# Features as max(x+1, min(exp, 1)), a new order of loads, and small steps moved between the engines of a Macaron block

**Trace summary.** The page is one execution under the profiler, slowest core; times in us unless marked ns, Lnnn a source line. Parts: engine busy times, 40 slices in busy tenths (PEclk is TensorE's granted clock), DMA queues, the critical chain, the costliest instruction groups (busy, mean ns, idle before and its releaser), DMA issues.

```text
span 118.5 us, 2817 instructions
## 1 busy us (share of the span) xinstructions
PE 107.8 (91%) x829; PEld 90.0 (76%) x829; DVE 100.8 (85%) x366; ACT 94.6 (80%) x191; POOL 86.3 (73%) x161
## 2 busy tenths in 40 slices
PE   6929697997999999999999999999999999999960
PEld 6929366884956988779887798698687888888860
DVE  0568999899699599998789999999998999995761
ACT  1227689999977979899799638999979999999740
POOL 6147888988998979978993885399991716955660
PEclk9995999999999999999999999999999999999999
DMA  2999000000000000000000000000000000063456
GB/s 61 305 281 250 11 8 0 0 3 0 3 0 6 0 3 0 0 0 6 0 0 0 6 0 3 0 3 6 0 0 0 0 8 3 0 177 94 117 149 177
DMA packets 9679, 4.97 MB, mean 42 GB/s; under 512 B 448, under 2 KB 9664, under 8 KB 9664
## 3 DMA queue, kind: packets, MB, share of 16 engines
q1 hardware_dynamic: 8464, 4.20, 12.5%
q10 hardware_dynamic: 1200, 0.59, 1.8%
HBM read 2.69 MB, written 2.10 MB: 40 GB/s over the span
## 4 chain that ended last, share of the span: by engine, by line
PE 51%; POOL 21%; DVE 8%; issue 7%; DMA 7%; ACT 3%; SPq 1%; POOLq 0%; ACTq 0%
POOL rstd L238 7%; DMA X<-x 7%; PE bank L1073 6%; PE bank L1058 6%; PE bank L1098 5%; PE bank L1042 5%; PE bank L1143 5%; PE bank L1219 5%; PE bank L1118 5%; PE bank L1131 4%; DVE stats L669 3%; PE bank L1196 2%; POOL X L262 2%; POOL X L282 2%; POOL neg_mean L236 2%
## 5 line engine op out<-in xcount | busy, mean ns | idle before, releaser
L400 ACT ACTIVATE xn<-X,shift,rstd 128x128 f32<-128x128 f32 x54 | 24.0, 492 | 4.6 <-POOL shift L240 4.5
L238 POOL TENSOR_TENSOR rstd<-var_eps,minus_half 128x4 f32<-128x4 f32 x24 | 24.5, 1022 | 0.0
L669 DVE BATCH_NORM_STATS2 stats<-X 128x6 f32<-128x128 f32 x96 | 20.5, 276 | 2.9 <-POOL X L282 2.4
L282 POOL TENSOR_TENSOR X<-X,gated 128x512 f32<-128x512 f32 x15 | 19.0, 1277 | 3.9 <-DVE gated L715 3.9
L1058 PE MATMUL bank<-xkT,W 128*128 128x512 f32 x32 | 16.7, 603 | 1.4 <-DVE xkT L704 1.4
L1098 PEld LDWEIGHTS bank<-Wv,kact 128*128 128x128 f32 x128 | 15.6, 192 | 3.0 <-issue 2.4
L1042 PE MATMUL bank<-ident,xn 128*128 128x128 f32 x96 | 14.5, 276 | 3.7 <-ACT xn L400 2.2
L1042 PEld LDWEIGHTS bank<-ident,xn 128*128 128x128 f32 x96 | 11.5, 144 | 7.5 <-issue 7.4
L1073 PEld LDWEIGHTS bank<-W,xrT 128*128 128x128 f32 x128 | 15.6, 192 | 1.9 <-issue 1.3
L1073 PE MATMUL bank<-W,xrT 128*128 128x128 f32 x128 | 16.8, 276 | 0.0
L1098 PE MATMUL bank<-Wv,kact 128*128 128x128 f32 x128 | 16.3, 275 | 0.0
(11 more groups left out here) (77 smaller groups left out, 235.3 us busy)
## 6 DMA issues: line engine op xcount, KB each, us to landing
X<-x SPq DMA_DIRECT2D x8, 256.0 KB, 7.5
out<-X SPq DMA_DIRECT2D x7, 256.0 KB, 2.3
W<-weights ACTq DMA_DIRECT2D x1, 448.0 KB, 5.7
out<-X SPq DMA_DIRECT2D x2, 128.0 KB, 2.2
ROW<-rows ACTq DMA_DIRECT2D x1, 128.0 KB, 6.7
COL<-columns ACTq DMA_DIRECT2D x1, 2.0 KB, 2.8
```

The source lines that it names most:

```text
L238: nc.gpsimd.tensor_tensor(rstd[r][:], var_eps[r][:], minus_half[:], ALU.pow).then_inc(rstd_ready, 1)
L282: nc.gpsimd.tensor_tensor(X[:, u % B], X[:, u % B], gated[u % 2][:], ALU.add).then_inc(x_gated, 1)
L400: done = nc.scalar.activation(xn[r][:, t, :], X[:, c, t, :], ACT.Identity, bias=shift[r][:, t:t + 1], scale=rstd[r][:, t:t + 1])
L669: last = nc.vector.bn_stats(stats[r][:, t, :], X[:, c, t, :])
```

**Starting point.**

| | before |
|---|---|
| median of 3 runs | 120.61 us (119.84 to 121.95) |
| profiled execution | 120.28 us, span 118.5 us |
| mean granted TensorE clock | 0.984 |
| TensorE matmul busy | 107.8 us (91%) |
| VectorE busy | 100.8 us (85%) |
| ScalarE busy | 94.6 us (80%) |
| GpSimd busy | 86.3 us (73%) |
| chain that ended last | PE 51%, POOL 21%, DVE 8%, issue 7%, DMA 7%, ACT 3% |

**Computes.**

```python
# x: (8, 512, 128) fp32; weights 128x128; 16 heads of 8
def _fm(t):
    return jax.nn.elu(t) + 1.0

def attn(x, wq, bq, wk, bk, wv, bv, wo, bo):
    q = _fm((x @ wq + bq).reshape(B, N, H, Dh))
    k = _fm((x @ wk + bk).reshape(B, N, H, Dh))
    v = (x @ wv + bv).reshape(B, N, H, Dh)
    kv = jnp.einsum('bnhd,bnhe->bhde', k, v)
    z = 1.0 / (jnp.einsum('bnhd,bhd->bnh', q, k.sum(axis=1)) + 1e-06)
    scores = jnp.einsum('bnhd,bhde,bnh->bnhe', q, kv, z)
    return scores.reshape(B, N, D) @ wo + bo

def ffn(x, W_r, W_k, W_v, mu_r, mu_k):
    x_prev = jnp.concatenate([jnp.zeros((B, 1, C), x.dtype), x[:, :-1, :]], axis=1)
    xr = mu_r * x + (1.0 - mu_r) * x_prev
    xk = mu_k * x + (1.0 - mu_k) * x_prev
    r = jax.nn.sigmoid(jnp.einsum('btc,dc->btd', xr, W_r))
    k = jnp.einsum('btc,dc->btd', xk, W_k)
    return r * jnp.einsum('btc,dc->btd', jnp.square(jax.nn.relu(k)), W_v)

x = x + 0.5 * ffn(layernorm(x), ...)
x = x + attn(layernorm(x), ...)
x = x + 0.5 * ffn(layernorm(x), ...)
```

**Patch.**

- The features become max(t + 1, min(exp(t), 1)). For k the bias row in PSUM holds bk + 1, ScalarE makes exp(PSUM - 1), and VectorE reads PSUM again for the maximum. For q ScalarE makes relu(-(q + bq)) and then exp of its negative, and VectorE takes the larger of that and q + bq + 1. The matmul that next overwrites the bank waits for VectorE instead of ScalarE.
- var + eps and the shift go from GpSimd to VectorE, and one scaling on GpSimd falls away. The small steps around the key sum and the denominator go from VectorE to ScalarE, as do the setup of a quarter of W_v, of the bv rows and of bv by wo. The stacking of bk goes to GpSimd.
- Of four tiles of a unit GpSimd normalises one (two in the last two units), VectorE one and ScalarE the rest; in unit 0 VectorE takes three and ScalarE one.
- x of unit 0 is loaded in two halves on two queues, the weights in two pieces, and the columns, the rows and the later x behind others.
- Unit 0 is transposed twice, into two banks, and its mix reads the second one. The last unit ends in three parts instead of two.
- All five lists of stages are in a new order; only the starts of those of VectorE and TensorE are shown.

```diff
--- before.py
+++ after.py
@@ -29,7 +29,9 @@
     UNITS = 3 * B
     LAST = UNITS - 1
 
-    POOLED = (1, 10)
+    SHARES = ((0, 3), (1, 1), (1, 1), (1, 1), (2, 1))
...
+            sp.dma_start(X[:, 0, 0:T // 2, :], tiles(x[0])[:, 0:T // 2, :]).then_inc(x_loaded[0], 16)
+            sp.dma_start(X[:, 1], tiles(x[1])).then_inc(x_loaded[1], 16)
+            sp.dma_start(X[:, 2], tiles(x[2])).then_inc(x_loaded[2], 16)
+            sp.dma_start(X[:, 3], tiles(x[3])).then_inc(x_loaded[3], 16)
+            sp.dma_start(X[:, 4], tiles(x[4])).then_inc(x_loaded[4], 16)
+            sp.dma_start(W[:, WQ:, :], w[:, WQ:, :]).then_inc(att_w_loaded, 16)
+            sp.dma_start(ROW[:], rows.partition_broadcast(P)).then_inc(rows_loaded, 16)
+            for c in range(5, B):
                 sp.dma_start(X[:, c], tiles(x[c])).then_inc(x_loaded[c], 16)
             for c in range(B - 1):
                 sp.wait_ge(x_gated, B + c + 1)
                 sp.dma_start(tiles(out[c]), X[:, c]).then_inc(stored, 16)
-            for h in range(2):
-                ts = slice(h * T // 2, (h + 1) * T // 2)
-                sp.wait_ge(last_gated, h + 1)
+            for n, ts in enumerate(LAST_PARTS):
+                sp.wait_ge(last_gated, n + 1)
                 sp.dma_start(tiles(out[B - 1])[:, ts, :], X[:, B - 1, ts, :]).then_inc(stored, 16)
-            sp.wait_ge(stored, 16 * (B + 1))
+            sp.wait_ge(stored, 16 * (B - 1 + len(LAST_PARTS)))
 
         @block.gpsimd
         def _(pool):
...
             def rstd_of(u):
 
                 r = u % 4
-                pool.wait_ge(mean_var_ready, u + 1)
+                pool.wait_ge(var_eps_done, u + 1)
                 if u >= 4:
-                    pool.wait_ge(xn_ready, u - 3)
-                    pool.wait_ge(xn_act_ready, u - 3)
-                nc.gpsimd.tensor_scalar(var_eps[r][:], mean_var[r][:, :, 1], 1.0, LN_EPS, ALU.mult,
-                                        ALU.add).then_inc(var_eps_done, 1)
-                nc.gpsimd.tensor_scalar(neg_mean[r][:], mean_var[r][:, :, 0], -1.0, 0.0, ALU.mult, ALU.add)
-                pool.wait_ge(var_eps_done, u + 1)
+                    pool.wait_ge(shift_ready, u - 3)
+                    if dved(u - 4):
+                        pool.wait_ge(xn_ready, dved(u - 4))
+                    if acted(u - 4):
+                        pool.wait_ge(xn_act_ready, acted(u - 4))
+                    if pooled(u - 4):
+                        pool.wait_ge(xn_pool_ready, pooled(u - 4))
                 nc.gpsimd.tensor_tensor(rstd[r][:], var_eps[r][:], minus_half[:], ALU.pow).then_inc(rstd_ready, 1)
+            @of(unit)
+            def normalize(u):
+                r, c, mine = u % 4, u % B, pool_tiles(u)
+                if not mine:
+                    return
                 pool.wait_ge(rstd_ready, u + 1)
-                nc.gpsimd.tensor_tensor(shift[r][:], neg_mean[r][:], rstd[r][:], ALU.mult).then_inc(shift_ready, 1)
-            @of(lambda u: pooled(u) > pooled(u - 1))
-            def normalize(u):
-                r, c = u % 4, u % B
-                pool.wait_ge(shift_ready, u + 1)
                 if u >= 4:
                     pool.wait_ge(t_ready, u - 3)
+                    if u == 4:
+                        pool.wait_ge(t0_copied, 1)
                     if att(u - 4):
                         pool.wait_ge(gram_ps_ready, atts(u - 4))
-                nc.gpsimd.tensor_scalar(xn[r][:, 0, :], X[:, c, 0, :], rstd[r][:, 0:1], shift[r][:, 0:1],
-                                        ALU.mult, ALU.add).then_inc(xn_pool_ready, 1)
+                for t in mine:
+                    last = nc.gpsimd.tensor_scalar(xn[r][:, t, :], X[:, c, t, :], mean_var[r][:, t, 0:1],
+                                                   rstd[r][:, t:t + 1], ALU.subtract, ALU.mult)
+                last.then_inc(xn_pool_ready, 1)
 
             @of(att)
...
+    def shares(u):
+        return SHARES[0 if u == 0 else 1 if u == 1 else 2 if u < 12 else 3 if u < 22 else 4]
...
 
         @block.scalar
         def _(act):
+            act.dma_start(X[:, 0, T // 2:T, :], tiles(x[0])[:, T // 2:T, :]).then_inc(x_half_loaded, 16)
+            act.dma_start(W[:, W_R:WQ, :], w[:, W_R:WQ, :]).then_inc(ffn_w_loaded, 16)
             act.dma_start(COL[:], columns).then_inc(columns_loaded, 16)
-            act.dma_start(W[:], weights.rearrange("(i p) d -> p i d", p=P)).then_inc(weights_loaded, 16)
-            act.dma_start(ROW[:], rows.partition_broadcast(P)).then_inc(rows_loaded, 16)
...
                     act.wait_ge(kf_ready, n - 2)
-                flat = [r[u % 2][:].rearrange("p t d -> p (t d)") for r in (ek, rk)]
-                nc.scalar.activation(flat[0], bank_k[:], ACT.Exp)
-                nc.scalar.activation(flat[1], bank_k[:], ACT.Relu).then_inc(ek_ready, 1)
+                if n == 1:
+                    act.wait_ge(feature_consts, 4)
+                nc.scalar.activation(ek[u % 2][:].rearrange("p t d -> p (t d)"), bank_k[:], ACT.Exp,
+                                     bias=minus_1[:, 0:1]).then_inc(ek_ready, 1)
 
             @of(att)
             def features_q(u):
@@ -467,8 +537,19 @@
                 act.wait_ge(aq_ready, n)
                 if n > 2:
                     act.wait_ge(qf_ready, n - 2)
-                nc.scalar.activation(eq[u % 2][:], bank_q[:], ACT.Exp, bias=COL[:, BQ:BQ + 1])
-                nc.scalar.activation(rq[u % 2][:], bank_q[:], ACT.Relu, bias=COL[:, BQ:BQ + 1]).then_inc(eq_ready, 1)
+                if n == 1:
+                    act.wait_ge(feature_consts, 4)
+                nc.scalar.activation(neg_q[u % 2][:], bank_q[:], ACT.Relu, bias=neg_bq[:, 0:1],
+                                     scale=-1.0).then_inc(neg_q_done, 1)
+            @of(att)
+            def exp_q(u):
+                n = atts(u)
+                act.wait_ge(neg_q_done, n)
+                if n > 2:
+                    act.wait_ge(qf_ready, n - 2)
+                nc.scalar.activation(eq[u % 2][:], neg_q[u % 2][:], ACT.Exp, scale=-1.0).then_inc(eq_ready, 1)
 
...
+            def spread_ksum(u):
+                n = atts(u)
+                act.wait_ge(ksum_ps_ready, n)
+                if n == 1:
+                    act.wait_ge(masks_made, 4)
+                if n > 2:
+                    act.wait_ge(kvo_ready, n - 2)
+                    act.wait_ge(den_ps_ready, n - 2)
+                nc.scalar.activation(ksum[u % 2][:], bank_d[:, 0:1], ACT.Copy).then_inc(ksum_copied, 1)
+                act.wait_ge(ksum_copied, n)
+                nc.scalar.activation(ksum_head[u % 2][:], head_of[:], ACT.Copy,
+                                     scale=ksum[u % 2][:, 0:1]).then_inc(ksum_ready, 1)
+            @of(att)
+            def take_den(u):
+                n = atts(u)
+                act.wait_ge(den_ps_ready, n)
+                if n == 1:
+                    act.wait_ge(feature_consts, 4)
+                if n > 2:
+                    act.wait_ge(den_back, n - 2)
+                nc.scalar.activation(den[u % 2][:], bank_d[:, P:2 * P], ACT.Identity,
+                                     bias=den_eps[:, 0:1]).then_inc(den_done, 1)
...
             @of(unit)
+            def add_eps(u):
+                r = u % 4
+                dve.wait_ge(mean_var_ready, u + 1)
+                if u >= 4:
+                    dve.wait_ge(rstd_ready, u - 3)
+                nc.vector.tensor_scalar(var_eps[r][:], mean_var[r][:, :, 1], LN_EPS, None,
+                                        ALU.add).then_inc(var_eps_done, 1)
+            @of(unit)
+            def shift_of(u):
+                r = u % 4
+                dve.wait_ge(rstd_ready, u + 1)
+                if u >= 4:
+                    dve.wait_ge(xn_act_ready, acted(u - 4))
+                nc.vector.scalar_tensor_tensor(out=shift[r][:], in0=mean_var[r][:, :, 0], scalar=-1.0, in1=rstd[r][:],
+                                               op0=ALU.mult, op1=ALU.mult).then_inc(shift_ready, 1)
+            @of(unit)
             def normalize(u):
-                r, c = u % 4, u % B
+                r, c, mine = u % 4, u % B, dve_tiles(u)
+                if not mine:
+                    return
                 dve.wait_ge(rstd_ready, u + 1)
                 if u >= 4:
                     dve.wait_ge(t_ready, u - 3)
+                    if u == 4:
+                        dve.wait_ge(t0_copied, 1)
                     if att(u - 4):
                         dve.wait_ge(gram_ps_ready, atts(u - 4))
-                for t in range(pooled(u) - pooled(u - 1), first_act_tile(u)):
+                for t in mine:
                     last = nc.vector.tensor_scalar(xn[r][:, t, :], X[:, c, t, :], mean_var[r][:, t, 0:1],
                                                    rstd[r][:, t:t + 1], ALU.subtract, ALU.mult)
                 last.then_inc(xn_ready, 1)
...
-                nc.vector.scalar_tensor_tensor(out=kf[u % 2][:], in0=ek[u % 2][:], scalar=1.0, in1=rk[u % 2][:],
```

(281 more changed lines are left out.)

532 lines of the change are left out of this document (295 added, 237 removed).

**Outcome.** Change in run time: +3.0%.

| | before | after |
|---|---|---|
| median | 120.31 us (4 runs) | 123.70 us (4 runs) |
| ratio, 95% interval | | 1.0295 (1.0222 to 1.0368) |
| profiled span | 118.5 us | 121.6 us |
| mean granted TensorE clock | 0.984 | 0.958 |
| busy PE / DVE / ACT / POOL, us | 107.8 / 100.8 / 94.6 / 86.3 | 110.4 / 103.5 / 95.7 / 86.8 |

The change made the kernel 3% slower: 3.4 us, where 1.0 us less was forecast. One slow run of the kernel before (121.95 us) counts in its median and not in the ratio.

What follows compares the result with a forecast made beforehand. TensorE was taken as the limit from the first feed-forward matmul to the last; 120.6 + 1.0 (later start) - 1.0 (idle time) - 0.7 (clock) - 0.3 (tail) = 119.6 us, range 116.6 to 122.6.

Steps and rivals of the forecast that it cites:

- TensorE sets the pace in the middle: First to last feed-forward matmul: TensorE is the limit, busy 39.75 of 40 us from 40 to 80; only new waits could show.
- the sum: Whole kernel: 120.6 + 1.0 - 1.0 - 0.7 - 0.3 = 119.6 us, made at the start.
- the longer query chain: Attention: Relu, Exp and maximum one behind the other, about 0.7 us longer in a period of about 5 us.
- Column constants at an estimated 4.8 us: Start: columns issued third land at 4.8 us instead of 3.6, so the first mix starts near 14 us: +1.
- One microsecond of TensorE's 1.4 us of idle time: From 20 to 40 us: statistics of x running further ahead may win back one of TensorE's 1.4 us idle.
- Half of the loss by the reduced clock stays away: TensorE clock, 0.78 from 10 to 15 us: half its cost of about 1.3 us may stay away, -0.7 in total.
- The tail in three parts saves 0.3 us: End of the kernel: the last unit's tail in three parts saves perhaps 0.3 us.
- GpSimd is relieved by about 10 us: GpSimd, mid-kernel: loses scalings and shift, 17 us in all, and takes 16 more normalised tiles of 0.47, 7.5 us.
- The way to be slower that was named: Late constants and TensorE's gap keep the clock low another 3 us, longer query chain opens attention waits: 123.5 us; slower 0.21.
- three gains: Terms of the forecast: idle time won back 1.0, reduced clock 0.7, tail 0.3 us, set against the start's +1.0.

**Why the prediction was wrong.**

The main cause of the slowdown, shown by runs: VectorE's list begins with the wait for the column constants, whose load the change moved from first to third on its queue. They landed at 6.74 us instead of 3.6, the statistics of unit 0 began at 6.94 us instead of 4.02, and everything behind them followed. The late load alone, put into the kernel before, gives 123.84 us (1.0303); taken out of the changed kernel, it leaves 120.78 us (1.0053); and with the load late but the statistics ahead of the wait the changed kernel takes 119.65 us (0.9956). With the columns loaded first the rest of the change, all new orders of stages included, costs half a per cent.

By the traces the last matmul comes 3.15 us later than before, and this adds up from three parts. At a whole clock (reached with 118 warm-up matmuls ahead of the first transpose) the first real matmul comes at 15.27 us instead of 13.74: 1.53. The half clock adds 0.92. From the first real matmul to the last it takes 100.44 us at a whole clock instead of 99.74: 0.70. With the statistics first this stretch is as long, 100.46 us, but begins at 12.38 us: the other new loads and orders had brought the start forward by 1.4 us, and the wait for the columns took that and more.

- **TensorE sets the pace in the middle, so nothing there can gain and only a new wait could show: right, and the sum left the new waits out.** TensorE is busy for 38.98 of the 40 us from 40 to 80 us after, and 39.75 before. It waits 1.02 us for VectorE ahead of 41.33 us; with the columns loaded first it waits as long ahead of 37.84 us, and another 0.54 us ahead of 67.68 us for the reciprocals of the denominator. The kernel before has no wait above 0.29 us after 30 us. Of the 0.70 us by which the stretch from first to last real matmul is longer, 0.4 are the product of bv and wo, which moved into it (0.38 us), and the rest are such waits (TensorE idles for 2.7 us in it instead of 2.4). Whether the longer query chain (Relu 0.68, Exp 0.63, maximum 0.74 us) has a part in the wait for the denominator was not tried.
- **Column constants at an estimated 4.8 us, so the first mix 1 us later: the wait was right, its size was wrong, and this is the first step that failed.** They came into use at 6.74 us, and the first mix came at 14.68 us instead of 12.97: +1.7, where the sum had +1.0. The estimate allowed for the 320 KB ahead on the same queue, but the queue with x ran at the same time: the profile shows 280 to 311 GB/s from 3 to 9 us. In the Trainium skill, "DMA: Bandwidth & Descriptors", section "Queues, rings and completion order", a transfer's semaphore increment lands only after every earlier write of that DMA engine, across its queues. By that rule the 2 KB are reported only after whatever the same DMA engines wrote before, for either queue; the trace agrees (4.9 us from issue to use for the 2 KB issued third, 2.8 us when issued first), but no run parts this rule from plain queueing.
- **One microsecond of TensorE's 1.4 us of idle time from 20 to 40 us won back: the second step that failed.** Even with the statistics ahead of the wait TensorE idles for 1.29 us of these 20, against 1.37 before, and a new wait of 1.02 us stands among them. The middle has no slack that takes up a late start either: a first real matmul 2.89 us later, at a whole clock in both, left the last one 2.87 us later.
- **Half of the loss by the reduced clock stays away: the third step, with the wrong sign.** The sum had 0.7 us of gain. The gap of TensorE grew from 2.19 to 3.66 us, and the half level, which had lasted from about 9 to 12 us, lasted from about 10 to 20. A whole clock made with extra warm-up matmuls gained 0.9 us at the last matmul. The Trainium skill, "TensorE: Matmul & The Clock Gate", section "What's actually happening", describes this gate between 1.2 and 2.4 GHz by recent activity; the trace agrees with the two levels (0.50 and 1.00 granted).
- **The tail in three parts saves 0.3 us: wrong, it saved nothing.** From the last matmul to the end it is 5.02 us before and 4.97 after.
- **GpSimd is relieved by about 10 us: wrong, but off the path.** A normalised tile took 0.81 us there instead of the 0.47 it was priced at, and GpSimd is busy for 86.8 us instead of 86.3.
- **The way to be slower that was named (late constants, a gap of TensorE, a low clock, 123.5 us) is what happened,** but for its last part: the changed kernel shows no new wait in attention. It had been given a chance of 0.21. The sum set three gains against a loss that the lists showed. Rows showed what the gains were to be taken from (the idle time, the low clock), but none showed that they would come; none did, and the loss was larger, so the sum came out on the other side.

**What to carry to other kernels.**

Where one engine is busy to the end, the time is its start plus its work: price every change of the start in full, and do not count on slack to swallow it. The first wait in an engine's list holds all that stands behind it, so put the work whose data lands first ahead of waits for constants, or load the constants first; here 2 KB issued behind large transfers came into use later than these did (6.7 against 5.4 us for the weights ahead of them). Warm-up matmuls kept the clock for certain only where they reached up to the first real work, and they gave back less than an earlier start does. And a small instruction moved to another engine can cost more there than its length: look at what runs beside it.

**What the runs showed of the hardware.**

- On GpSimd the same tile of 128x128 took 0.457 us (median) as multiply and add with rstd and shift, and 0.798 us as subtract and multiply with the mean and rstd. The two forms differ in their operations and in where the scalar operands lie; which of them makes it slow was not tried.
- A VectorE instruction on 128x4 values, usually 0.16 us long (median), took 1.13 us when it ran beside a GpSimd addition of 128x512, and ended with it. The timeline of the kernel after, VectorE and then GpSimd:

```profile
38.32 1.13 DVE L836 TENSOR_SCALAR var_eps<-mean_var 128x4 f32<-128x4 f32 x1
```

```profile
38.15 1.28 POOL L306 TENSOR_TENSOR X<-X,ROW 128x512 f32<-128x512 f32 x1
```

The one ends at 39.45 us and the other at 39.43. The Trainium skill, "SBUF — State Buffer", section "Who interferes with whom", calls the port pair that VectorE and GpSimd share an exclusive lock, held for a whole instruction, and counts VectorE's `tensor_scalar` among the operations that can take it; these two rows agree.

This instruction is one of the small steps that the change moved from GpSimd to VectorE. In the kernel after, VectorE is busy behind it without a gap up to the mix that TensorE waits for:

```profile
39.37 0.86 DVE L811 BATCH_NORM_STATS2 stats<-X 128x6 f32<-128x128 f32 x4
...
40.26 0.38 DVE L826 BATCH_NORM_AGGREGATE mean_var<-stats 128x2 f32<-128x6 f32 x4
...
40.56 0.72 DVE L880 SCALAR_TENSOR_TENSOR xkT<-bank,prev_mu,xkT 128x511 f32<-128x511 f32 x1
...
41.33 1.13 PE L1244 MATMUL bank<-xkT,W 128*128 128x512 f32 x2 [1.02 <-DVE xkT L880]
```

The variants with the columns loaded first and with the statistics first have the same long instruction (1.13 and 1.14 us) and the same wait of TensorE behind it (1.01 and 1.02 us), so comparing them does not show its price. That the long instruction causes the wait, and that an order without it would gain up to 1 us, is likely from these rows but was not tried.
